# Layer 0 of a four-layer network: decay rows reach the partitions by DMA through DRAM, and GpSimd adds the causal mask, in place of matmuls into PSUM

## The diff under test

The three-part split of `fg` goes, with one of the two `gs` tiles. In its place SyncE stores the decay rows of an image (12 partitions, 1024 f32) to a DRAM tensor and reads them back for each group, 512 f32 repeated to all 128 partitions, into one of four `dx` buffers (two before). GpSimd adds the 128x128 mask to the four heads in place, and ScalarE takes the exponential in place. The identity and mask matmul and the four decay matmuls of a group go. The rest of the diff is not shown: places in memory, a zeroing that waits for other events, and semaphores of the preparation that are merged under fewer names.

```diff
         self.ypa = ar([128, 34, 34])
         self.ypb = ar([128, 18, 34])
         at = ar.at
-        self.dx = [ar([128, 512]) for _ in range(2)]
+        self.dx = [ar([128, 512]) for _ in range(4)]
         self.px = [ar([128, 512]) for _ in range(3)]
         self.qd = [ar([128, 4, 128]) for _ in range(3)]
         self.sml = Arena(ar.tile, at)([128, 5, 96])
-        self.fl = [Arena(ar.tile, at + 1024)([128, 1024]), self.qq[:, 1, :], self.qq[:, 2, :]]
+        self.fl = [Arena(ar.tile, at + 2048)([128, 1024]), self.qq[:, 1, :], self.qq[:, 2, :]]
         self.kt = [ar([128, 384]) for _ in range(2)]
         self.v1 = [ar([128, 396]) for _ in range(2)]
         self.cst = [ar([128, 3, 132]) for _ in range(2)]
...
@@ -824,13 +820,11 @@
         dve.wait_ge(*S("gate_pe", b, "k"))
         dve.tensor_copy(self.gat[:, :, 12:24], ps[:, 128:224].rearrange("p (c g) -> p c g", c=8)).then_inc(*S.mark("gate_dve", b, "tk"))
         dve.wait_ge(*S("gate_dve", b, "k"))
-        for q, v in enumerate((fg, g2)):
-            dve.wait_ge(*S("gate_act", b, "first", q))
-            dve.tensor_tensor(v, v, self.gs[q][0:12, :], AL.subtract).then_inc(*S.mark("gate_dve", b, "second", q))
-        yield
-        for q, v in enumerate((fg, g2)):
-            dve.wait_ge(*S("gate_act", b, "back", q))
-            dve.tensor_tensor(v, v, (self.sqf, ig)[q], AL.subtract).then_inc(*S.mark("gate_dve", b, "third", q))
+        dve.wait_ge(*S("gate_act", b, "first"))
+        dve.tensor_tensor(g2, g2, self.gs[0:12, :], AL.subtract).then_inc(*S.mark("gate_dve", b, "second"))
+        yield
+        dve.wait_ge(*S("gate_act", b, "back"))
+        dve.tensor_tensor(g2, g2, ig, AL.subtract).then_inc(*S.mark("gate_dve", b, "third"))
         yield
         dve.wait_ge(*S("gate_pe", b, "gam"))
...
                 act.activation(g2, g2, ACT.Exp).then_inc(*S.mark("gate_act", b, "g"))
             if n == 3:
-                act.wait_ge(*S("zero_gs", b))
+                act.wait_ge(*S("zero", "gates", b))
                 act.wait_ge(*S("gate_act", b, "g"))
-                act.wait_ge(*S("gate_dve", b, "b"))
-                for q in range(2):
-                    act.activation(self.gs[q][0:12, :], (fg, g2)[q], ACT.Copy).then_inc(*S.mark("gate_act", b, "first", q))
+                act.activation(self.gs[0:12, :], g2, ACT.Copy).then_inc(*S.mark("gate_act", b, "first"))
             if n == 4:
                 act.wait_ge(*S("gate_dve", b, "tk"))
-                for q in range(2):
-                    act.wait_ge(*S("gate_dve", b, "second", q))
-                    act.activation(self.gs[q][32:44, :], (fg, g2)[q], ACT.Copy).then_inc(*S.mark("gate_act", b, "mid", q))
-                for q in range(2):
-                    act.wait_ge(*S("gate_act", b, "mid", q))
-                    act.activation((self.sqf, ig)[q], self.gs[q][32:44, :], ACT.Copy).then_inc(*S.mark("gate_act", b, "back", q))
+                act.wait_ge(*S("gate_dve", b, "second"))
+                act.activation(self.gs[32:44, :], g2, ACT.Copy).then_inc(*S.mark("gate_act", b, "mid"))
+                act.wait_ge(*S("gate_act", b, "mid"))
+                act.activation(ig, self.gs[32:44, :], ACT.Copy).then_inc(*S.mark("gate_act", b, "back"))
             if n == 5:
-                for q in range(2):
-                    act.wait_ge(*S("gate_dve", b, "third", q))
-                    act.activation(self.gs[q][64:76, :], (fg, g2)[q], ACT.Copy).then_inc(*S.mark("gate_act", b, "last", q))
+                act.wait_ge(*S("gate_dve", b, "third"))
+                act.activation(self.gs[64:76, :], g2, ACT.Copy).then_inc(*S.mark("gate_act", b, "last"))
             yield
         yield
...
     def pool_project(self, pool, b):
         S = self.S
-        pool.wait_ge(*S("pv_pe", b - 1, 23))
-        pool.memset(self.gs[1], 0.0).then_inc(*S.mark("zero_gs", b))
-        yield from skip(9)
+        pool.wait_ge(*S("qt_pe", b - 1, 1, 2))
+        pool.wait_ge(*S("ln_pe", b, 1, "var"))
+        pool.memset(self.gs, 0.0).then_inc(*S.mark("zero", "gates", b))
+        yield from skip(8)
+        for n in range(2):
+            self.pool_mask(pool, b, n)
+        yield
+
+    def pool_mask(self, pool, b, n):
+
+        S, dx = self.S, self.dx[n % 4].rearrange("p (h n) -> p h n", h=4)
+        pool.wait_ge(*S("ct", 0))
+        pool.wait_ge(*S(f"rows{n % 4}", "decay", b, n))
+        pool.tensor_tensor(dx, dx, self.mk.unsqueeze(1).to_broadcast([128, 4, 128]), AL.add).then_inc(*S.mark("zero", "later", b, n))
+
+    def pool_chunks(self, pool, b):
+        for n in range(24):
+            if n < 22:
+                self.pool_mask(pool, b, n + 2)
+            yield
+
+    def sp_project(self, sp, b):
+
+        S = self.S
+        yield from skip(2)
+        sp.wait_ge(*S("gate_dve", b, "b"))
+        sp.dma_start(self.dram["decay"][b % 2].rearrange("c h n -> h c n"), self.gb[1].rearrange("p (c n) -> p c n", c=8)).then_inc(*S.landed("store", "decay", b))
+        yield from skip(3)
+        sp.wait_ge(*S("store", "decay", b))
+        sp.wait_ge(*S("norm_dve", b - 1, "out"))
+        for n in range(3):
+            self.sp_rows(sp, b, n)
+        yield from skip(4)
+
+    def sp_rows(self, sp, b, n):
+        S, (c, g) = self.S, divmod(n, 3)
+        sp.wait_ge(*S("p_dve", b, n - 4) if n > 3 else S("p_dve", b - 1, 20 + n))
+        src = self.dram["decay"][b % 2, c:c + 1, 4 * g:4 * g + 4].rearrange("c h n -> c (h n)").to_broadcast([128, 512])
+        sp.dma_start(self.dx[n % 4], src).then_inc(*S.landed(f"rows{n % 4}", "decay", b, n))
+
+    def sp_chunks(self, sp, b):
+        for n in range(24):
+            if n < 21:
+                self.sp_rows(sp, b, n + 3)
+            yield
 
 
...
@@ -1014,14 +1046,6 @@
             i.then_inc(*S.mark("t_pe", b, c, "v"))
             for g in range(3):
                 n = 3 * c + g
-                pd, free = B.take(("pd", b, n), ("d_act", b, n))
-                pe.wait_ge(*free)
-                pe.wait_ge(*S("gate_act", b, "last", 0))
-                pe.matmul(pd[:, :], self.idb, self.mkb, start=True, stop=False)
-                for j in range(4):
-                    h = 4 * g + j
-                    i = pe.matmul(pd[:, 128 * j:128 * j + 128], self.esb[:, 32 * h:32 * h + 1].to_broadcast([76, 128]), self.gs[0][:, sl], start=False, stop=j == 3)
-                i.then_inc(*S.mark("d_pe", b, n))
                 ps, free = B.take(("s", b, n), ("p_dve", b, n))
                 pe.wait_ge(*free)
                 pe.wait_ge(*S("qd", b, n))
...
@@ -1066,7 +1090,7 @@
         for c in range(8):
             for g in range(3):
                 n = 3 * c + g
-                dx, px = self.dx[n % 2], self.px[n % 3]
+                dx, px = self.dx[n % 4], self.px[n % 3]
                 if n < 23:
                     diagonal(n + 1)
                 dve.wait_ge(*S("s_pe", b, n))
@@ -1100,12 +1124,11 @@
             act.activation(self.v1[c % 2].rearrange("p (h d) -> p h d", h=12)[:, :, 0:32], B("v1", b, c)[:, 0:384].rearrange("p (h d) -> p h d", h=12), ACT.Copy).then_inc(*S.mark("v1_act", b, c))
             for g in range(3):
                 n = 3 * c + g
-                dx = self.dx[n % 2]
-                act.wait_ge(*S("d_pe", b, n))
-                act.wait_ge(*S("p_dve", b, n - 2))
+                dx = self.dx[n % 4]
+                act.wait_ge(*S("zero", "later", b, n))
                 act.table(ACT.Exp)
                 for j in range(4):
-                    i = act.activation(dx[:, 128 * j:128 * j + 128], B("pd", b, n)[:, 128 * j:128 * j + 128], ACT.Exp, bias=self.gat[:, c, 4 * g + j:4 * g + j + 1])
+                    i = act.activation(dx[:, 128 * j:128 * j + 128], dx[:, 128 * j:128 * j + 128], ACT.Exp, bias=self.gat[:, c, 4 * g + j:4 * g + j + 1])
                 i.then_inc(*S.mark("d_act", b, n))
                 if n:
                     back((n - 1) // 3, (n - 1) % 3)
```

More of the change, by code:

```diff
@@ L541, in __init__ @@
         self.bup = ar([128, 6])
-        self.mkb = ar([128, 512], BF16)
-        self.idb = ar([128, 128], BF16)
+        self.mk = ar([128, 128])
         self.esb = ar([76, 3 * 128], BF16)
@@ L548, in __init__ @@
         self.h0 = ar([128, 3, 512])
+        self.gs = Arena(ar.tile, ar.at)([76, 1024], BF16)
         self.sq1 = ar([128, 3, 512])
-        self.sqf = self.sq1[0:12, 0:2, :].rearrange("p a b -> p (a b)")
         self.lnr = self.sl = self.yo = ar([128, 3, 512])
@@ L575, in __init__ @@
         self.mp = ar([12, 8])
-        self.gs = [ar([76, 1024], BF16), Arena(ar.tile, at + 512)([76, 1024], BF16)]
         self.top = ar.at
-        self.mk, self.es = self.zs[0][:, 0, 0:512], self.zs[0][0:76, 1, 0:384]
+        self.es = self.zs[0][0:76, 1, 0:384]
         self.gw = self.zs[0][:, 2, 0:216]
@@ L590, in act_setup @@
         act.dma_start(self.ct, self.dram["CA"]).then_inc(*S.landed("ca"))
-        act.dma_start(self.mk, self.dram["CT"][:, 0:512]).then_inc(*S.landed("ct", 0))
```

(111 more changed lines are left out.)

6 lines of the change are left out of this document (3 added, 3 removed).

## What the kernel has to compute

```python
def step(carry, inp):
    Cst, nst, mst = carry
    qt, kt, vt, it, ft = inp
    log_f = jax.nn.log_sigmoid(ft)
    m_new = jnp.maximum(log_f + mst, it)
    f_s = jnp.exp(log_f + mst - m_new)[..., None]
    i_s = jnp.exp(it - m_new)[..., None]
    C_new = f_s[..., None] * Cst + i_s[..., None] * (vt[..., :, None] * kt[..., None, :])
    n_new = f_s * nst + i_s * kt
    denom = jnp.maximum(jnp.abs(jnp.einsum('bhd,bhd->bh', n_new, qt)), 1.0)[..., None]
    h = jnp.einsum('bhde,bhe->bhd', C_new, qt) / denom
    return ((C_new, n_new, m_new), h)
...
    h = _layernorm(seq, ln_w, ln_b)
    x_in, z = jnp.split(h @ w_up + b_up, 2, axis=-1)
    ...
    hs = _mlstm_scan(qh, kh, vh, i_pre, f_pre)
    ...
    h_out = (hn + skip * x_act) * jax.nn.silu(z)
    return seq + (h_out @ w_down + b_down)
```

## Baseline

| what | value |
|---|---|
| time of the profiled execution | 9247.95 us |
| its span | 9246.0 us |
| TensorE matmul, busy | 7740.7 us (84%) |
| VectorE, busy | 5808.5 us (63%) |
| ScalarE, busy | 3476.6 us (38%) |
| GpSimd, busy | 1493.2 us (16%) |
| DMA bytes | 773.68 MB |
| transfer of 384 KB from x, issue to landing | 6.5 us |

### Profiler output for the unedited kernel

One profiled execution on the slowest core, in us unless ns is written; L12 is line 12 of the kernel. 1 busy time (PEld: TensorE's weight loads), 2 busy tenths in 40 slices (PEclk: granted clock), 3 DMA queues, 4 the chain that ended last, 5 costly groups with the idle time before them and its releaser, 6 DMA issues.

```text
span 9246.0 us, 96330 instructions
## 1 busy us (share of the span) xinstructions
PE 7740.7 (84%) x36398; PEld 3563.7 (39%) x36398; DVE 5808.5 (63%) x10373; ACT 3476.6 (38%) x6472; POOL 1493.2 (16%) x1256
## 2 busy tenths in 40 slices
PE   7999999999999995668888888888888888888865
PEld 4444444444444442113333333333333333333333
DVE  4556655655555554357667667766866766776645
ACT  3334333334333331434442533443344344344410
POOL 0000000000000000003312321331332132133123
PEclk8999999999999997669898888989889888988987
DMA  0000000000000001015444544554544455454445
GB/s 35 6 9 8 7 8 7 8 7 8 7 8 13 8 4 63 9 46 155 151 120 127 157 139 109 163 158 118 137 150 138 112 162 150 117 153 153 120 128 172
DMA packets 194350, 773.68 MB, mean 84 GB/s; under 512 B 41100, under 2 KB 42200, under 8 KB 193504
## 3 DMA queue, kind: packets, MB, share of 16 engines
q0 software_dynamic: 92160, 453.06, 15.5%
q1 hardware_dynamic: 100416, 312.40, 12.9%
q10 hardware_dynamic: 1312, 2.07, 0.1%
HBM read 514.22 MB, written 101.47 MB: 67 GB/s over the span
## 4 chain that ended last, share of the span: by engine, by line
PE 37%; DVE 10%; ACT 6%; DMA 4%; SPq 3%; issue 3%; POOL 0%; DVEq 0%; POOLq 0%; ACTq 0%
PE ps L2092 9%; PE ps L2325 6%; PE ps L2528 4%; DVE arena L1802 3%; SPq L2562 3%; PE ps L2102 3%; PE ps L2539 3%; PE ps L2030 2%; DMA arena<-arena 2%; PE ps L2016 2%; PE ps L2509 2%; PE ps L2284 1%; PE ps L2055 1%; PE ps L2071 1%; DVE arena L400 1%
## 5 line engine op out<-in xcount | busy, mean ns | idle before, releaser
L2358 POOL DMA_INDIRECT arena<-img,arena x1152 | 1369.5, 1189 | 2850.8 <-DMA img<-arena 1995.7
L2219 DVE SCALAR_TENSOR_TENSOR arena<-arena 128x384 f32<-128x384 f32 x1152 | 748.8, 650 | 438.2 <-DMA arena<-img,arena 434.5
L1802 DVE TENSOR_REDUCE arena<-ps 128x2 f32<-128x1024 f32 x768 | 896.2, 1218 | 189.8 <-PE ps L2071 184.7
L1946 ACT ACTIVATE arena<-ps 128x512 f32<-128x512 f32 x1536 | 817.1, 604 | 401.0 <-PE ps L2102 399.6
L2528 PE MATMUL ps<-arena 128*64 128x512 f32 x3072 | 805.0, 652 | 133.9 <-DMA arena<-arena 133.9
L2092 PE MATMUL ps<-arena 128*64 128x512 f32 x3072 | 917.1, 701 | 0.0
L2325 PE MATMUL ps<-arena 128*96 128x128 f32 x4608 | 645.8, 303 | 112.2 <-DVE arena L2208 112.1
L2325 PEld LDWEIGHTS ps<-arena 128*96 128x96 f32 x4608 | 602.5, 185 | 267.3 <-issue 267.3
L1075 DVE TENSOR_TENSOR arena<-ps,arena 128x512 f32<-128x512 f32 x384 | 265.7, 692 | 606.4 <-PE ps L1028 486.5
L1108 ACT ACTIVATE arena<-ps,arena 128x128 f32<-128x128 f32 x1536 | 436.7, 367 | 544.6 <-PE ps L1023 544.2
L964 POOL MEMSET arena<- 76x1024 bf16 x16 | 15.2, 949 | 3290.7 <-PE ps L990 3290.7
(11 more groups left out here) (339 smaller groups left out, 12305.9 us busy)
## 6 DMA issues: line engine op xcount, KB each, us to landing
arena<-arena SPq DMA_DIRECT2D x1024, 144.5 KB, 2.8
img<-arena SPq DMA_DIRECT2D x162, 384.0 KB, 2.4
arena<-y SPq DMA_DIRECT2D x32, 768.0 KB, 5.6
arena<-img,arena POOLq DMA_INDIRECT x1152, 4.6
arena<-x SPq DMA_DIRECT2D x32, 384.0 KB, 6.5
y<-arena SPq DMA_DIRECT2D x32, 384.0 KB, 3.1
out<-arena SPq DMA_DIRECT2D x16, 768.0 KB, 4.3
arena<-x SPq DMA_DIRECT2D x16, 512.0 KB, 4.5
```

Of the source, the lines that this page charges most:

```text
L1802: dve.tensor_reduce(out, self.wides[B.at("max", b, g, n, h) // 2].rearrange("p (a b) -> p a b", a=2), AX.X, AL.max).then_inc(*S.mark("max_ ...
L1946: act.activation(self.p[n % 6], B("score", b, n)[:, :], ACT.Exp).then_inc(*S.mark("p_act", b, n))
L2219: dve.scalar_tensor_tensor(gb[:, 0:384], gb[:, 384:768], pp[:, 1, n:n + 1], gb[:, 0:384], AL.mult, AL.add).then_inc(*S.mark("corner_x", b, n))
L2358: pool.indirect_dma_start(self.g[n % 6], None, img, bass.IndirectOffsetOnAxis(ap=ii[:, n:n + 1], axis=0)).then_inc(*S.landed(f"gather{n % ...
```

## Timing with the edit

The edit saved 2.3% of the run time.

The changed kernel takes 9031.63 us (9024.75 to 9043.61, four runs) against 9249.49 us for the kernel before beside it: ratio 0.9765, 95% interval 0.9748 to 0.9782.

The account below looks back on a forecast made before the run. The prediction took TensorE to bound layer 0, busy 464.55 of 500 us. From 9246.7 us it took 173 (decay matmuls) and 25 (split), added 64 (VectorE waits) and 15 (GpSimd): 9128 us, range 9060 to 9225.

Parts of the forecast that it names:

- A group of decay matmuls costs 0.45 us, 173 us in all: Layer 0, TensorE: distance from first decay matmul to score matmul, 0.45 us, times 384 groups, 173 us leaving its path.
- TensorE will wait 4 us more an image for VectorE, 64 us given back: Groups without a convolution piece: VectorE becomes about as long as TensorE, which waits more often; 4 us an image, 64 us.
- the 15 us for GpSimd's interference: Layer 0 groups: GpSimd working beside VectorE may slow the small copies somewhat, taken as 15 us added.
- The forget-gate half of the split saves 25 us: Before the state decay: two VectorE subtractions and four ScalarE copies go, 1 to 2 us an image, about 25 us.
- GpSimd's additions take 1.0 us and slow the small copies, 15 us: Each group: mask addition about 1.0 us for 128x512, scaled from 1509 ns for 128x768, against some 4 us a group.
- ScalarE's exponentials, said to stay as long: Each group's exponentials on ScalarE: claimed to take as long as before the change.
- The strongest way to the other side: Additions hold VectorE's copies 1 us in 384 groups, rows late: some 250 us added against 198 removed, near 9300; slower chance 0.12.
- The row transfers are never waited for: Row copies issued three groups, some 12 us, ahead, several times a 384 KB transfer, so neither should be waited for.

## Afterwards

### Why the prediction was right on the direction and wrong on the size

**The main cause.** The kernel became faster by 218 us because two things left TensorE together: the decay matmuls, and the PSUM bank that they took in every group. With the bank alone put back (TensorE takes it in turn and waits until it is free, but writes nothing) the kernel took 9303.2 us, with the matmuls alone, written into the bank of the scores, 9117.2 us, with both 9245.7 us, against 9031.6 us changed and 9249 before. If the bank is taken away first and the work second, the bank is worth 129 us and the work 86 us. In the other order taking the work away costs 57 us and the bank is worth 272 us: either way the bank is the larger part.

**"A group of decay matmuls costs 0.45 us, 173 us in all": right as an issue distance, not as a price.** TensorE's work in the chunk stage fell by 10.4 us an image, 166 us. But the same matmuls put back without a bank of their own cost only 86 us: part of them ran in time that TensorE otherwise waits (its idle time fell from 6.8 to 4.0 us an image), and the other matmuls became quicker with them (98.6 to 95.1 us), since the granted clock was higher (0.93 to 1.00 instead of 0.92 to 0.95 in the stage of the 24 groups).

**"TensorE will wait 4 us more an image for VectorE, 64 us given back": this is the step that failed.** With the 15 us for GpSimd's interference the forecast had 79 us of added waiting. Measured, TensorE's idle time in the chunk stage (the 24 groups of an image) fell from 9.1 to 6.8 us an image, 37 us in all. The wait for the query copies did grow, from 1.3 to 1.9 us. But before the change it also waited 7.3 us an image for PSUM banks that VectorE empties late, and after it 3.7: the waits for the banks of the transposed keys (2.1 us) and of the next image's mean (1.5 us) vanished with the extra takers of banks. The forecast had not counted banks at all, though the wait stood in the trace before: in the last chunk of an image the transposes for v waited 2.67 us for VectorE, and nothing but a bank can hold them. The gain forecast was 173 + 25 - 64 - 15 = 119 us. Add 116 for this step (79 us of waiting that did not come, 37 us that went), and take off 25 for the gates and 7 for the work, and it is the 203 us that 16 images of the mean length give; the chunk stages of all 16 images are 207 us shorter. The profiled runs differ by 220 us: some 4 us more lie ahead of the first image, and 10 in the other layers.

**"The forget-gate half of the split saves 25 us": wrong, it saved nothing.** The stages around the gates last 2.7, 39.3 and 2.5 us after and 2.7, 39.2 and 2.5 before. VectorE and ScalarE were relieved where TensorE wasn't waiting for that half: its one wait there, before the transposes of the gates, took 0.7 us before and 0.8 after.

**"GpSimd's additions take 1.0 us and slow the small copies, 15 us": right in kind, too small in size.** They took 1.15 us in the mean and copies within SBUF rose from 215 to 262 ns; without the additions (and without decays and mask in the result) the kernel took 9005.1 us, so they cost 26.5 us. ScalarE's exponentials, said to stay as long, took 389 ns instead of 367, with the additions and without them. The strongest way to the other side, in which each addition holds VectorE's copies up by a whole microsecond, didn't come about: the four copies of a group took 0.19 us longer.

**"The row transfers are never waited for": right for the engines that count.** GpSimd waited for rows before its additions, but ScalarE sat idle 0.4 us in all before its exponentials. The reason given was loose: a lead of 12 us is under twice the 6.5 us of a 384 KB transfer from x, not several times it. What made it hold is that a row transfer landed in 3.3 us. Without the transfers as well the kernel took 8984.4 us, 21 us less, in ranges that overlap.

**What stays open.** The kernel with work and bank put back equals the kernel before, although it has the additions, which cost the changed kernel 26.5 us, and the transfers, which cost up to 21 us. Part of the answer is that the additions disturb it less: copies within SBUF took 234 ns in it, 262 ns in the changed kernel and 215 ns without additions. Whether something else of the change saves time there as well, ScalarE no longer waiting for TensorE being one candidate (VectorE's waits for ScalarE were 101 us before), no run isolates.

### What to carry to other kernels

A matmul that goes takes its turn in the PSUM rotation with it. So read, ahead of the change, which matmuls wait for the engine that empties a bank, and write down who takes which bank, with the matmul and without it; with four or five banks in turn, going from nine banks taken a chunk to six was worth more here than the work itself. The distance of two starts is what a matmul adds to the queue, but its price can be half of that or even negative where it fills waits and keeps the clock up; so what "leaves the path" in a stage with idle time is an interval, not a number.

### What the runs showed of the hardware

TensorE's clock answered to short waits. With one more bank taken for each group and no matmul added, the idle time in the stage of the 24 groups rose from 6.8 to 12.9 us an image, the granted clock fell from between 0.92 and 0.95 to between 0.84 and 0.90, and the same instructions took 10.4 us longer, more than the 6.1 us of added waiting. Filling those waits with matmuls whose results nobody reads made the kernel 57 us faster (9303.2 to 9245.7). The Trainium skill, "TensorE: Matmul & The Clock Gate", section "A second HAM failure mode: psum-queue depth-cycling", tells of a kernel in which TensorE idles briefly between groups of matmuls as it cycles through PSUM banks, and the clock goes back and forth between its two levels. The timeline of the kernel with the bank alone put back agrees: two matmuls of 1.02 us take 2.08 us after a wait of 1.81 us.

GpSimd slowed some VectorE instructions and left others alone. Beside its additions copies from SBUF went from 215 to 262 ns and the state update, which reads two SBUF operands, from 351 to 412 ns; the product, which reads PSUM and SBUF, stayed at 691 to 692 ns and the copies that read PSUM at 255 ns. The Trainium skill, "GPSIMD Engine Reference", section "8. Key points", says that GpSimd shares its SBUF interfaces with VectorE and contends with VectorE instructions in a 2-port mode or with two SBUF inputs. The state update, with two SBUF inputs, agrees, and so do the product and the copies from PSUM, with at most one; in which mode the copies from SBUF ran, no run here shows.
